# Mask order on VectorE and the place of ScalarE's widenings in a graph kernel's counting stage

## What was changed

VectorE makes the even key mask of a set before the odd block mask instead of after it. ScalarE's four widenings for the next pair come ahead of the evictions of duos 1, 4, 7 and 10 instead of 8, 14, 20 and 26 (of 32).

```diff
                             for n in range(PW // BATCH):
                                 blocks(j, 2 * n)
                                 lows(j, n)
+                                keys(j, 2 * n)
                                 blocks(j, 2 * n + 1)
-                                keys(j, 2 * n)
                                 keys(j, 2 * n + 1)
...
                                 if d == LAG // DUO + 2 and j >= 2:
                                     copy_gathered(j - 2)
-                                if d >= 8 and d % 6 == 2 and j + 1 < ND:
-                                    expand(j + 1, d // 6 - 1)
+                                if d < 12 and d % 3 == 1 and j + 1 < ND:
+                                    expand(j + 1, d // 3)
                                 act.wait_ge(duos_made, DUOS * j + d + 1)
```

## What the kernel has to compute

```python
def reference(x, src, dst, ...):
    # layer 0: three sums over the edges' sources, self loops added once more
    norm = dinv[src] * dinv[dst]
    def gcn(h, W, b):
        m = (h @ W)[src] * norm[:, None]
        return jax.ops.segment_sum(m, dst, num_segments=N) + b
    h_nuc = jax.nn.elu(gcn(X[:, :32], W_nuc, b_nuc))
    h_surf = jax.nn.elu(gcn(X[:, 32:], W_surf, b_surf))
    h_fused = jnp.concatenate([h_nuc, h_surf], axis=1)
    x = _layernorm(x + jax.nn.softmax(gcn(h_fused, W_fuse, b_fuse), axis=1))
    # layer 1
    y = _mlp3(x[source], WM1, bM1, WM2, bM2, WM3, bM3)
    z = jax.ops.segment_sum(y, destination, num_segments=N)
    x = _layernorm(x + _mlp3(jnp.concatenate([x, z], axis=-1), WU1, ..., bU3))
```

## The kernel as it stood

| | |
|---|---|
| median of 3 runs | 2156.57 us (2145.8 to 2158.29) |
| profiled execution | 2151.88 us, span 2150.1 us |
| PE, busy share of the span | 88% |
| DVE | 56% |
| ACT | 42% |
| POOL | 61% |
| granted clock, mean | 0.972 |
| counting stage, 130 to 870 us | PE 683.93, DVE 652.34, ACT 643.41, POOL 586.54 us busy of 740 |

### One profiled run, no edit

The page is one execution under the profiler, slowest core; times in us unless marked ns, Lnnn a source line. Parts: engine busy times, 40 slices in busy tenths (PEclk is TensorE's granted clock), DMA queues, the critical chain, the costliest instruction groups (busy, mean ns, idle before and its releaser), DMA issues. The chain is left out here.

```text
span 2150.1 us, 42386 instructions
## 1 busy us (share of the span) xinstructions
PE 1895.8 (88%) x17277; PEld 1663.3 (77%) x17277; DVE 1196.0 (56%) x2265; ACT 907.5 (42%) x1880; POOL 1315.1 (61%) x1115
## 2 busy tenths in 40 slices
PE   0149999999899899897999999996989999999997
PEld 0138888888788788676898988885668999999964
DVE  6789899998899799363234344445531011111158
ACT  6559898998799789462000000001310000000043
POOL 3258888788878884111777777771127777777610
PEclk9999999999999999997999999997989999999998
DMA  4334444544554354104887878770068787878502
GB/s 121 94 131 193 189 190 185 205 187 167 197 195 186 146 196 194 61 0 190 326 316 276 313 270 305 283 268 6 0 238 316 291 310 293 307 287 306 203 14 47
DMA packets 73836, 430.20 MB, mean 200 GB/s; under 512 B 33879, under 2 KB 38000, under 8 KB 58928
## 3 DMA queue, kind: packets, MB, share of 16 engines
q1 hardware_dynamic: 35600, 377.48, 44.8%
q0 software_dynamic: 35024, 40.44, 7.3%
q10 hardware_dynamic: 3024, 9.64, 1.1%
HBM read 289.40 MB, written 138.07 MB: 199 GB/s over the span
## 5 line engine op out<-in xcount | busy, mean ns | idle before, releaser
L903 POOL DMA_INDIRECT rows<-table_dram,row_idx x1032 | 1246.6, 1208 | 468.6 <-issue 304.6
L1309 PE MATMUL ps_sum<-region,HL 128*128 128x256 fp8e4 x7644 | 888.0, 275 | 10.6 <-DMA region<-counts_dram 5.5
L1309 PEld LDWEIGHTS ps_sum<-region,HL 128*128 128x128 f16 x7644 | 747.3, 99 | 98.2 <-DMA region<-counts_dram 5.8
L1158 ACT ACTIVATE region<-ps_cnt 128x392 uint16<-128x392 f32 x1248 | 600.1, 514 | 89.9 <-PE ps_cnt L1196 78.5
L1175 PE MATMUL ps_out<-region,HL 128*128 128x256 fp8e4 x3822 | 631.8, 274 | 1.6 <-ACT sums_t L1112 1.6
L1196 PE MATMUL ps_cnt<-hot_k,hot_l 128*128 128x196 bf16 x2496 | 564.6, 252 | 49.7 <-DVE hot_k L1056 49.7
L1175 PEld LDWEIGHTS ps_out<-region,HL 128*128 128x128 f16 x3822 | 357.5, 98 | 31.2 <-issue 2.3
L1334 ACT ACTIVATE sums_t<-ps_sum 128x256 f32<-128x256 f32 x78 | 29.9, 383 | 767.9 <-PE ps_sum L1309 723.6
L1196 PEld LDWEIGHTS ps_cnt<-hot_k,hot_l 128*128 128x128 bf16 x2496 | 249.6, 100 | 78.5 <-ACT region L1158 47.5
L1056 DVE TENSOR_TENSOR hot_k<-hot_b,weight 128x1600 bf16<-128x1600 bf16 x312 | 294.7, 986 | 1.4 <-PE ps_cnt L1196 1.4
L911 DVE TENSOR_TENSOR hot_g<-rel,iota_k 128x512 f16<-128x512 f16 x258 | 108.9, 424 | 329.3 <-PE ps_g L941 327.9
(11 more groups left out here) (191 smaller groups left out, 1322.4 us busy)
## 6 DMA issues: line engine op xcount, KB each, us to landing
region<-counts_dram SPq DMA_DIRECT2D x76, 3136.0 KB
counts_dram<-region SPq DMA_DIRECT2D x39, 3136.0 KB, 10.3
rows<-table_dram,row_idx POOLq DMA_INDIRECT x1032
table_dram<-HL ACTq DMA_DIRECT2D x21, 448.0 KB, 7.5
out_dram<-X SPq DMA_DIRECT2D x13, 224.0 KB
region<-row_first_in SPq DMA_DIRECT2D x1, 832.0 KB, 4.5
region<-edge_rows_in,row_of POOLq DMA_INDIRECT x25, 3.7
region<-edge_rows_in SPq DMA_DIRECT2D x1, 345.0 KB
```

What stands on the lines that cost most here:

```text
L903: nc.gpsimd.indirect_dma_start(out=rows[:, TB * k + i, :], out_offset=None, in_=self.table, in_offset=bass.IndirectOffsetOnAxis(ap=row_idx ...
L1158: nc.scalar.activation(duo_out(buffer(j), d), duo_in(d), ACT.Copy).then_inc(evicted, 1)
L1309: mm = nc.tensor.matmul(ps_sum[:, t % 2, 0:DP], HL[:, h, :], counts8[slot(t)][:, h, :], start=h == 0, stop=h == NB - 1)
```

## Expected

TensorE was taken to set the pace, 18.0 us a pair falling to 17.2, with VectorE at 17.1 just fitting. From 2156.6 us, 28 us for the pair-start wait and 5 for gathers came off: 2123 us, 8 in 10 between 2096 and 2148.

## On the chip

Faster: a run takes 2.6% less time than it did.

| | before | after |
|---|---|---|
| median | 2152.21 us (4 runs, 2145.8 to 2158.29) | 2095.49 us (4 runs, 2094.59 to 2096.34) |
| profiled execution | 2151.88 us, span 2150.1 us | 2096.34 us, span 2094.4 us |

The ratio is 0.9737, with a 95% interval of 0.9702 to 0.9772: 57 us less. The instructions are the same in number and kind; only waits went.

What follows compares the result with a forecast made beforehand.

Steps and rivals of the forecast that it cites:

- The wait at the pair's start: Counting stage, each pair's start: VectorE's wait for ScalarE's last widening delays TensorE 0.8 to 0.9 us; early widenings remove it.
- The price of the new order: VectorE's odd block mask directly ahead of the key mask reading it: an estimated 0.12 us lost four times a pair.
- The gathers: GpSimd's index transfers: small gaps in VectorE's stream may shorten them, cutting TensorE's 14.6 us of row waits by say 5.
- The fear on the other side: Losing VectorE's long idle at pair starts starves GpSimd's transfers: seven more 5.5 us spells, about 2167 us; slower by over 1%: 0.07.

## Review

### Why the prediction was wrong in size

The forecast was 2123 us, with 2096 to 2148 as its range; 2095.5 us was measured. The direction and the first mechanism were right, and one term of the sum was put at 5 us where 22 to 32 were measured. Another 4 us of the miss come from the start of the sum: it set out from 2156.6 us, the median of three runs, and with a fourth the median of the kernel before is 2152.2.

**The wait at the pair's start: right.** It was said that VectorE waits for ScalarE's last widening once a pair, that TensorE pays 0.8 to 0.9 us of it, and that 28 us would come back. The undisturbed pair went from 17.93 to 17.13 us, 0.80 x 38 = 30 us.

**The price of the new order: right in kind, and it cost nothing of note.** In the new order the odd key mask waits for the block mask just ahead of it. A stop of 0.10 us (0.19 us between starts, where 0.12 was estimated) four times a pair was seen. VectorE was expected at 17.1 us a pair against TensorE's 17.2, and TensorE was busy for 578.1 of 580 us between 200 and 780 us with the reorder, and for 578.3 without it. With the early widenings alone the kernel took 2091.05 us (ratio 0.9717, 0.9673 to 0.9761), with the reorder as well 2095.49 us (0.9737, 0.9702 to 0.9772): the reorder adds nothing to the widenings that can be measured.

**The gathers: the term that failed.** The sum gave the starved index transfers 5 us, out of the 14.6 us that TensorE waited for gathered rows, and gave no reason for the third that it took. Taking them away alone was worth 32 us: with one stop of 0.10 us a pair added to the kernel before, in the second set of 16 groups, no transfer took over 1.85 us where 28 had taken 2.6 to 11.6, and the kernel went from 2155.52 to 2123.77 us (ratio 0.9853, 0.9834 to 0.9873) while its undisturbed pair stayed at 17.93 us. The profiled executions of the two are 23 us apart. A stall costs more than the wait in its row. The stretches of the kernel before around one of them (stretch, its length, busy us and instructions of PE, PEld, DVE, ACT, POOL, granted clock, share of the DMA engines, GB/s):

```profile
561.00:576.00 15.00, 14.19 (x148) 12.91 (x146) 13.50 (x20) 13.19 (x31) 13.48 (x6) 1.00 0.40 152
576.00:582.40 6.40, 0.94 (x11) 0.71 (x9) 4.24 (x7) 1.41 (x4) 5.18 (x5) 0.82 0.96 385
582.40:587.00 4.60, 4.60 (x31) 3.71 (x32) 0.34 (x1) 1.85 (x4) 3.38 (x5) 0.50 0.20 46
```

TensorE waits 5.46 us for the rows; then its granted clock is 0.50, the 1.2 GHz level, and in 4.60 us it does 31 matmuls where 15 us of the stretch before held 148. That pair takes 26.06 us, and 18.47 in the kernel with the stop in the second set: 7.6 us for a wait of 5.5. The loss sits in few pairs. Six pairs of the kernel before took over 19.5 us, 131.9 us together, and 110.6 us in the kernel with the stop; the other 31 pairs behind the first differ by 0.2 us in sum. So where the waits for gathered rows come to 14.6 us, the traces show 21 us lost. GpSimd's own account would have shown how close it was: 586.5 of 740 us busy and 100 more between transfers, with 5 waits for a free buffer against 33 after.

**The main cause, outright.** The 57 us are about 30 us of a wait at each pair's start that the early widenings end, and about 27 us, by subtraction, that are put down to starved transfers (GpSimd instructions that issue a gather and are held up beside a packed VectorE); the traces place 22 of them in the six slowest pairs. The transfers no longer starve because VectorE now makes short stops: where one starts at the place at which they starved, 0.18 to 0.19 us into the third low mask of a pair, it takes 1.85 us, 22 times of 22. Early widenings alone give all of it (2091 us), the reorder alone 43 us (2108 us against 2150.8), and the two together no more than the first: with either alone no transfer took over 2 us, so both end the same starvation. In the full change VectorE stops 0.10 us four times a pair; with the widenings alone it is stopped by TensorE, 44 times for 0.3 us a time.

**The fear on the other side: wrong in sign.** It was said that losing VectorE's long idle at the pair's start might let transfers starve for several pairs. What matters is not how much VectorE idles: between 200 and 780 us it was idle for 65 us before and for 14 after. It is where it stops. Most long transfers of the kernel before start at one place of a pair, in its third set. With one stop of 0.10 us a pair in the second set, ahead of the place, none starved; with one in the fourth set, behind it, 33 did. There a transfer ended 0.82 us after VectorE had stopped for 0.11 us and took 6.25 us; in the kernel before it ended 0.82 us after VectorE had stopped for 1.40 us at the pair's end and took 8.38 us.

**Not every starved transfer waited for a stop.** Of the 28 in the kernel before, 23 ended 0.81 to 0.82 us after VectorE stopped. The other five, of 2.64 to 4.47 us, ended 0.90 us after VectorE started an addition that reads one operand from PSUM; four of them without any stop, the fifth 0.13 us after one had begun. One of them, GpSimd's line and then VectorE's:

```profile
642.08 4.47 POOL L903 DMA_INDIRECT rows<-table_dram,row_idx  x1 [0.31 <-issue]
645.66 0.28 DVE L816 TENSOR_TENSOR Hf<-Hf,ps_node 128x128 f32<-128x128 f32 x1
```

It ended at 646.55 us. In the kernel with the stop in the fourth set six more ended in this way.

**What stays open.** Why most transfers starve at one place is not explained. In the kernel before, 29 started 0.18 to 0.19 us into the third low mask and 23 of them starved; the other six, also behind 9.03 us without a stop, took 1.85 us. Nor was it tried whether the early widenings alone avoid the starvation by their breaks or by shifting the transfers off that place; none of that kernel's transfers started there. And the medians price the starvation at 27 to 36 us where the traces show 23 at most; the difference is not accounted for.

### What to carry to other kernels

- Where GpSimd issues gathers beside a packed VectorE, look at the longest transfer instruction, not the mean. A tail of 8 us above a median of 1.3 us is starvation; one added dependence that stops VectorE for 0.1 us ahead of the place cured it and gave 1.5%.
- Price a stall by the length of the period it falls in against the same period without it, not by its wait alone: here 14.6 us of waits stood against 21 us lost, and in the one that was looked into the granted clock was 0.50 for 4.6 us behind the wait.
- Split a change of two parts before crediting either. Here the parts gave 60 and 43 us alone and 57 together.

### What the runs showed of the hardware

- A starved transfer instruction of GpSimd ended 0.81 to 0.82 us after VectorE's stream was next broken, in 23 of 28 cases of the kernel before, and a break of 0.10 us was enough. The other five ended 0.90 us after the start of a VectorE addition with one operand in PSUM. A transfer takes 0.94 us where VectorE is idle.
- Back-to-back instructions of VectorE, each at most 1.22 us long and all of them tensor-tensor operations on two SBUF inputs, held transfers up for so long that they took 8.4 us, and one 11.55 us. The Trainium skill, page "SBUF — State Buffer", section "Who interferes with whom", says that `tensor_tensor` with both inputs in SBUF contends with GpSimd's reads, tells of a probe in which it did not stall a DMA, and infers the reason: the making of descriptors needs the write interface. The trace agrees with the contention. The gather instructions here were held up, 23 of them beside nothing but such operations. They also read their row numbers from SBUF, so the inference can hold all the same; no run tells whether their reads or their writes were blocked. The same page, section "SBUF: two separate sides", has the loser of the shared port blocked until the instruction that holds it ends; here a transfer of 8.38 us stayed blocked over ten instructions in a row (449.67 to 457.42 us).
- A break can also work ahead of time: with a stop 3.0 us before it, a transfer at the critical place (0.18 to 0.19 us into the third low mask of a pair, where most starved) took 1.85 us in each of 33 pairs, and with one 2.1 us before it in each of 22. The addition with an operand in PSUM stands 1.2 us ahead of the same place and did not have this effect: 23 of 29 starved. No run shows by what means.
